# A third weight buffer on a third queue, and per-bank waits, in the second matrix product of two MLPs

### What does this kernel compute?

```python
def _layer(x, wqkv, qs, ksc, wo, lg, lb, w1, b1, w2, b2):
    ...
    x = x + o @ wo
    h = shift_token(x)
    mu = h.mean(-1, keepdims=True)
    var = h.var(-1, keepdims=True)
    h = (h - mu) / jnp.sqrt(var + 1e-05) * lg + lb
    h = h @ w1 + b1
    a, g = jnp.split(h, 2, axis=-1)
    h = a * jax.nn.gelu(g, approximate=False)
    x = x + h @ w2 + b2
    return x
```

### What does the change do?

The `w2` buffers become three. Step `j` uses buffer `j % 3`, loaded by the queue of SyncE, ScalarE or GpSimd. The first step of a half no longer waits for the last of the eight writes of the half before; its matmul into bank `c` waits for the write of bank `c`.

```diff
--- before.py
+++ after.py
@@ -1342,7 +1342,7 @@
             xt = self.sbuf(f"xt{l}", (128, NCH, MEGA), BF16, es)
             w1a = [self.sbuf(f"w1a{l}_{i}", (128, NCH, 128), BF16, es) for i in range(2)]
             w1g = [self.sbuf(f"w1g{l}_{i}", (128, NCH, 128), BF16, es) for i in range(2)]
-            w2b = [self.sbuf(f"w2b{l}_{i}", (128, HID), BF16, es) for i in range(2)]
+            w2b = [self.sbuf(f"w2b{l}_{i}", (128, HID), BF16, es) for i in range(3)]
             gout = self.sbuf(f"gout{l}", (128, MEGA), BF16, es)
             c12 = self.sbuf(f"c12_{l}", (2, H2), BF16, es)
             c2row = self.sbuf(f"c2row{l}", (1, H2), BF16, es)
@@ -1355,7 +1355,7 @@
 
             dw1a = [s.new_dma_sem(f"m{l}w1a{i}") for i in range(2)]
             dw1g = [s.new_dma_sem(f"m{l}w1g{i}") for i in range(2)]
-            dw2 = [s.new_dma_sem(f"m{l}w2{i}") for i in range(2)]
+            dw2 = [s.new_dma_sem(f"m{l}w2{i}") for i in range(3)]
             dmisc = s.new_dma_sem(f"mm{l}", group=True)
             t_b1 = s.dma("gpsimd", c2row[0:1, :], inp[f"b1row{l}"][:, :], dmisc, deps=gate)
             t_m2 = s.dma("gpsimd", misc2[:, :], inp["ones2row"][:, :], dmisc)
@@ -1372,7 +1372,8 @@
             t_stg2 = None
             t_c12done = None
             t_w1free = [None, None]
-            t_w2free = [None, None]
+            t_w2free = [None, None, None]
+            t_evc = [None] * NCH
             t_repread = None
             t_sqw = None
             t_smm = None
@@ -1588,17 +1589,20 @@
                 for half in range(2 if Nm > 512 else 1):
                     nn = min(Nm - 512 * half, 512)
                     for j in range(22):
-                        sl = j % 2
-                        l2 = s.dma("sync" if sl == 0 else "scalar", w2b[sl][:, :],
+                        sl = j % 3
+                        l2 = s.dma(("sync", "scalar", "gpsimd")[sl],
+                                   w2b[sl][:, :],
                                    self.w2bf[l][128 * j:128 * (j + 1), :], dw2[sl],
                                    deps=[t_w2free[sl], self.t_wcast]
-                                   + (gate if (mi == 0 and half == 0 and j < 2) else []))
+                                   + (gate if (mi == 0 and half == 0 and j < 3) else []))
                         for c in range(NCH):
                             deps = []
                             if c == 0 and j == 0:
-                                deps = [l2, t_h, t_ev]
+                                deps = [l2, t_h]
                             elif c == 0:
                                 deps = [l2]
+                            if j == 0:
+                                deps = deps + [t_evc[c]]
                             mm = s.add("tensor", lambda t, c=c, j=j, sl=sl, half=half, nn=nn, st=(j == 0), sp=(j == 21): t.matmul(
                                 P[c][:, 0:nn], w2b[sl][:, 128 * c:128 * (c + 1)],
                                 h_buf[:, j, 512 * half:512 * half + nn],
@@ -1612,6 +1616,7 @@
                             P[c][:, 0:nn], sb[f"b2_col{l}"][:, c:c + 1],
                             sb["X"][:, c, m0 + 512 * half:m0 + 512 * half + nn],
                             ALU.add, ALU.add), [t_stg2] if c == 0 else [ev])
+                        t_evc[c] = ev
                     if m0 + 512 * half <= HALO - 1 < m0 + 512 * half + nn:
                         ev = s.add("vector", lambda v: v.tensor_mul(
                             sb["X"][:, :, HALO - 1:HALO], sb["X"][:, :, HALO - 1:HALO],
```

### Where does the old version spend its time?

One profiled execution on the slowest core, in us unless ns is written; L12 is line 12 of the kernel. 1 busy time (PEld: TensorE's weight loads), 2 busy tenths in 40 slices (PEclk: granted clock), 3 DMA queues, 4 the chain that ended last, 5 costly groups with the idle time before them and its releaser, 6 DMA issues.

```text
span 11771.1 us, 79936 instructions; the slowest of 8 cores (11711.9 to 11771.1 us)
## 1 busy us (share of the span) xinstructions
PE 7000.0 (59%) x29322; PEld 2980.3 (25%) x29322; DVE 2984.9 (25%) x4764; ACT 1650.0 (14%) x2817; POOL 91.8 (1%) x137
## 2 busy tenths in 40 slices
PE   0488555443555555567678764555555667778731
PEld 0133212111222222223223222222222222223211
DVE  0011233333322322221211212323323221221234
ACT  0011111111222222110000100222222200000100
POOL 1000000000000000000000000000000000000000
PEclk9999777776555656566899987555555566989965
DMA  9402200001000000001222222000000001222221
GB/s 117 54 1 20 31 3 8 8 8 22 2 1 1 1 2 1 0 14 24 58 66 65 52 70 65 2 1 1 2 1 1 0 19 23 64 61 73 55 58 50
DMA packets 610364, 325.73 MB, mean 28 GB/s; under 512 B 489212, under 2 KB 541036, under 8 KB 608448
## 3 DMA queue, kind: packets, MB, share of 16 engines
q0 software_dynamic: 65056, 79.23, 5.6%
q1 hardware_dynamic: 310496, 137.55, 4.6%
q10 hardware_dynamic: 234432, 103.83, 3.5%
HBM read 374.31 MB, written 59.77 MB: 37 GB/s over the span
## 4 chain that ended last, share of the span: by engine, by line
PE 50%; DVE 22%; DMA 10%; issue 7%; ACT 6%; another core or an unknown queue 4%; DVEq 1%; ACTq 0%; POOL 0%; SPq 0%; POOLq 0%
PE M1b L1545 6%; PE M0b L1545 6%; DMA w2b<-w2bf 4%; DMA w1g<-w1bf 4%; PE kps L492 3%; PE vps L503 2%; PE M0b L1602 2%; PE M1b L1602 2%; PE p2b L753 2%; PE p2b L659 2%; PE p2b L638 1%; PE L0b L1124 1%; DMA x1t<-x1b 1%; PE L0b L1257 1%
## 5 line engine op out<-in xcount | busy, mean ns | idle before, releaser
L1602 PE MATMUL M0b<-hbuf,w2b 128*128 128x512 bf16 (+1 forms) x1760 | 409.2, 386 | 173.4 <-DMA w2b<-w2bf 121.8
L1545 PE MATMUL M0b<-xt,w1a 128*128 128x512 bf16 (+1 forms) x1760 | 450.8, 405 | 89.1 <-DVE xt L1504 69.1
L1545 PE MATMUL M1b<-xt,w1a 128*128 128x512 bf16 x1408 | 406.7, 441 | 77.1 <-DVE xt L1504 56.7
L1545 PE MATMUL M0b<-xt,w1g 128*128 128x512 bf16 (+1 forms) x1760 | 409.2, 378 | 58.3 <-DMA w1g<-w1bf 56.5
L492 PE MATMUL kps<-WkSb,X_g 128*128 128x512 bf16 x656 | 182.4, 428 | 425.7 <-DMA WvSb<-Wv 425.7
L1602 PE MATMUL M1b<-hbuf,w2b 128*128 128x512 bf16 x1408 | 352.6, 401 | 126.6 <-DMA w2b<-w2bf 84.7
L1578 DVE SCALAR_TENSOR_TENSOR hbuf<-M0b,gout 128x512 bf16<-128x512 f32 x220 | 143.4, 652 | 997.7 <-ACT gout L1570 985.9
L1545 PE MATMUL M1b<-xt,w1g 128*128 128x512 bf16 x1408 | 355.2, 398 | 19.2 <-DMA w1g<-w1bf 17.5
L1578 DVE SCALAR_TENSOR_TENSOR hbuf<-M1b,gout 128x512 bf16<-128x512 f32 x176 | 121.8, 692 | 869.0 <-ACT gout L1570 859.5
L1232 ACT ACTIVATE pt<-L0b,mrowH 128x512 bf16<-128x512 f32 (+1 forms) x320 | 213.7, 671 | 716.5 <-PE L0b L1229 614.4
L1232 ACT ACTIVATE pt<-L1b,mrowH 128x512 bf16<-128x512 f32 (+1 forms) x320 | 213.7, 671 | 667.6 <-PE L1b L1229 567.0
(11 more groups left out here) (371 smaller groups left out, 10957.7 us busy)
## 6 DMA issues: line engine op xcount, KB each, us to landing
w1a<-w1bf SPq DMA_DIRECT2D x198, 256.0 KB, 3.3
w1g<-w1bf ACTq DMA_DIRECT2D x198, 256.0 KB, 3.4
w2b<-w2bf SPq DMA_DIRECT2D x198, 256.0 KB, 2.6
w2b<-w2bf ACTq DMA_DIRECT2D x198, 256.0 KB, 2.6
w1bf<-w POOLq DMA_DIRECT2D x8, 2816.0 KB, 208.5
outT<-fin_o SPq DMA_DIRECT2D x32, 512.0 KB, 3.5
w2bf<-w POOLq DMA_DIRECT2D x8, 1408.0 KB, 278.7
X_g<-x_extT POOLq DMA_DIRECT2D x4, 2624.0 KB, 43.6
```

Of the source, the lines that this page charges most:

```text
L1545: mm = s.add("tensor", lambda t, banks=banks, wt=wt, half=half, fin=fin, nn=nn, st=(fin == 0): t.matmul(banks[half][:, 0:nn], wt[:, fin, : ...
L1602: mm = s.add("tensor", lambda t, c=c, j=j, sl=sl, half=half, nn=nn, st=(j == 0), sp=(j == 21): t.matmul(P[c][:, 0:nn], w2b[sl][:, 128 * c: ...
```

### How long did it take before?

| what | value |
| --- | --- |
| time, median of 2 runs | 11845.28 us (11835.47 to 11855.09) |
| the profiled execution: its own time, its span | 11772.66 us, 11771.1 us |
| TensorE, VectorE, ScalarE busy | 59%, 25%, 14% of the span |
| chain of work that ended last, by engine | PE 50%, DVE 22%, DMA 10% |
| the chain's share of loads of `w2`, of `w1`'s gate half | 4%, 4% |
| TensorE idle before the `w2` matmuls, until a load landed | 206.5 us, 230 times |
| the same, until VectorE had written `X` (line 1610) | 63.4 us, 9 times |
| one such write of a bank by VectorE | 0.75 us (median) |

### Faster or slower?

Run time went down by 2.0%.

The changed kernel took 11665.14 us (median of 13 runs) against 11879.15 us for the kernel before (median of 10 runs beside it), 214.0 us less. The ratio is 0.9799, with a 95% interval of 0.9733 to 0.9866: about 2.0% faster, and whether it is more or less than 2% stays open. The profiled execution took 11558.8 us with a span of 11557.2 us, 213.9 us less than the span before.

A forecast was written before the change was run, and what follows sets the result against it. The forecast took waits for weight loads to bound the second product: about 125 us from loads plus 17 us from writes, about 142 us, less 20 us for the clock, gave 11720 us, range 11610 to 11840 us.

The forecast's parts named there:

- The term of the loads: Second product, inside a half: a third buffer cuts 206 us of waits for loads to 80 us, gaining about 125 us.
- the forecast's 80 us: Second product: every third step still waits some 0.6 us for its GpSimd load, over 132 loads, 80 us left.
- The term of the writes: Nine boundaries between halves: the next half's first step runs under the writes, saving about 1.9 us each, 17 us.
- 20 us off: Second product: without gaps its granted clock comes nearer to 0.81, an estimated loss of 20 us.
- The slower outcome: First product: granted clock stays at 0.81 through most of it, some 250 us longer, near 11980 us; no chance of its own.

### Why the forecast had the right sign and half the size

The forecast was 11720 us, 125 us or 1.1% below the 11845 us from which it started, with a range of 11610 to 11840 us. The measured 11665.14 us lies in the range, but the kernel before took 11879.15 us beside it, so the gain was 214.0 us. Most of the difference is one term, that of the loads. A tile of tokens goes through the second product in two halves; a half has 22 steps, and a step is one load of 256 KB of `w2` and eight matmuls.

**The main cause.** The third weight buffer makes the kernel faster. With three buffers on three queues, and the wait between the halves left as it was, the kernel ran at 0.9802 of the time before, and the stage of the second product (nine tiles, median of the cores) fell from 1085.2 to 876.4 us. With the bank-by-bank waits alone it ran at 0.9960 and that stage fell by 18.2 us. The whole change gave 0.9799 and 223.6 us, close to the sum of the two. With three buffers fed by only the SyncE and ScalarE queues, and the bank-by-bank waits, it ran at 0.9747, so the third queue isn't the cause. This kernel and the one with the bank-by-bank waits alone differ in the number of buffers and in nothing else, and the stage took 831.6 us with three and 1067.0 us with two.

**What bounded the stage.** The forecast said that loads set the pace of the second product, because with two buffers a load starts only when the step two before it is done. That was right: TensorE's waits for these loads were 206.5 us before, 34.1 us with three buffers and the old wait between the halves, and 59.8 us with the whole change, where 25.7 us of them stand before the second halves of the tiles, which used to wait for VectorE's writes.

**The term of the loads was too small.** The forecast took 206 us as all that the loads cost, and 80 us of it as left over, so a gain of about 125 us; with three buffers and the old wait between the halves that stage gave 208.8 us. Both numbers of the term failed.

First, 206.5 us is not the whole price. The idle time counted before a matmul begins when the one before it ends. In a stream the next matmul starts before that end: one lasts 0.379 us (median), and the starts are 0.216 us apart where nothing waits. Each wait therefore costs about 0.379 - 0.216 = 0.163 us beside its idle time. For 230 waits that is 37 us, and 244 us in all before; with three buffers and the old wait, 34.1 + 53 x 0.163, 43 us. The difference, an estimate from these rows, is 201 us, near the 208.8 us measured. The starts of the matmuls in the traces say the same without an estimate: beyond 0.216 us after the matmul before them, the first matmuls of steps 1 to 21 came 236.1 us late in sum before and 41.0 us with three buffers and the old wait (17 full halves, median of the six cores whose trace has every matmul). What makes up the rest of the 208.8 us was not isolated. The forecast had the larger price in hand: its 2.33 us for a step, against 1.75 us without waits, makes 0.58 us for each of the 374 steps of the 17 full halves, 217 us. The Trainium skill, "TensorE: Matmul & The Clock Gate", sections "Single matmul latency" and "Back-to-back issue gap", gives by its formulas 379 ns for one matmul of 512 columns and, for isolated matmuls, about 216 ns between starts at full clock. The trace has both figures. For a sustained stream with weight loads between the matmuls the second section gives about 131 ns, and there the trace differs: 114 such matmuls without a wait, in the kernel with three buffers on two queues, took 24.63 us, 216 ns each.

Second, the GpSimd loads cost less than forecast. The forecast took 3.9 us to land, from a load that reads float32 and writes bfloat16, plus the hand-over, 4.1 us in all, and 0.6 us of wait for each of 132 loads. The plain copy landed in 2.9 us (median), and the chain shows 0.48 us from the end of the step to its issue and 0.14 us from landing to the matmul: 0.48 + 3.01 + 0.14 = 3.63 us, against two steps of 1.73 us. That is about 0.2 us of idle time, not 0.6. With the lost overlap it is 0.4 us in that stretch, where three steps take 5.6 us and 24 x 0.216 = 5.2 us would do. Over the 17 full halves of the kernel after, on those six cores, the steps that read GpSimd's buffer came 33.8 us late in sum, 0.28 us each, and those of the other two buffers together 5.4 us. There are also 126 GpSimd loads, seven in each of 18 halves, and not 132. The kernel that gave these loads to the other two queues spent 764.1 - 735.6 = 28.5 us less in its 18 halves; this is what is left of the forecast's 80 us.

**The term of the writes was a little small.** Running the first step of a tile's second half under VectorE's eight writes was put at 1.9 us for each of nine boundaries between halves, 17 us. Alone it saved 18.2 us of the stage. In the whole change the gap between halves fell by (68.5 - 34.3) / 9 = 3.8 us each, and the first step behind it grew by some 0.9 us, so it saved about 2.9 us each, 26 us. The forecast used the eight matmuls of a step at full clock, 1.90 us; after the 7 us in which TensorE waited for the eight writes, in the kernel before, the granted clock was 0.57 over the next 4 us, and that first step took 3.47 us.

The kernel before at one boundary: the step in the chain of waits (start us, us, what), then two stretches (busy time and count of PE, PEld, DVE, ACT and POOL, then granted clock, DMA share, GB/s):

```profile
5699.20 3.47 PE M0b L1602 x8
...
5692.00:5699.00 7.00, 0.19 (x1) 0.00 (x0) 5.95 (x8) 0.00 (x0) 0.00 (x0) 0.76 0.12 37
5699.00:5703.00 4.00, 3.80 (x11) 1.46 (x12) 0.06 (x1) 0.00 (x0) 0.00 (x0) 0.57 0.00 0
```

**The clock was no source of the gain.** In the first tile of layer 0 the granted clock of the second product was 0.93 before and 0.92 after, while the stretch shrank from 123.4 to 97.6 us. Over all nine tiles it was 0.91 before and 0.92 after (median of the cores, from the clock records of the traces). The forecast took 20 us off because the denser second product would run nearer to 0.81; that did not show. The stretches from the first weight load to the last write, same columns, kernel before:

```profile
5638.60:5762.00 123.40, 86.96 (x352) 33.44 (x352) 12.01 (x16) 0.00 (x0) 0.00 (x0) 0.93 0.33 94
```

Kernel after:

```profile
5643.90:5741.50 97.60, 82.80 (x345) 34.45 (x352) 12.01 (x16) 0.00 (x0) 7.51 (x14) 0.92 0.43 119
```

**The slower outcome did not come.** The forecast's rival was that without the gaps the granted clock would stay near 0.81 through most of the first product, the one with `w1`. Over seven tiles, normalisation and first product took 1729.3 us before and 1736.1 us after, at a granted clock of 0.905 in both (medians of the cores). On the slowest core one tile of layer 1 was slower after, kernel before and kernel after, normalisation and first product, same columns:

```profile
10510.20:10761.10 250.90, 202.62 (x830) 73.41 (x830) 63.96 (x66) 37.44 (x50) 0.00 (x0) 0.91 0.21 47
```

```profile
10334.40:10604.10 269.70, 222.42 (x814) 76.88 (x830) 63.93 (x65) 37.44 (x50) 0.00 (x0) 0.82 0.19 43
```

That tile was 18.8 us longer at 0.82. That the denser second product caused it is not shown, and the traces do not bear it out: in the kernel before, the tile ahead of this one took 259.7 us at 0.86 on the slowest core, and in the kernel with three buffers on two queues, whose second product was the shortest, the clock records show no stretch at 0.81 on any core. The profiles are of one execution of each.

In sum, between the slowest core of the one profile and that of the other (cores 7 and 6), the second product gave 1092.7 - 873.5 = 219.2 us, the seven tiles of first product took 18.4 us back, and the rest of the program, which the change does not touch, differed by 13.1 us; the span fell by 213.9 us. The forecast had 142 us and 20 us. That its 20 us lie near the 18.4 us is chance: it took them off for the second product, and in the median of the cores the first product lost 6.8 us.

### What carries over to other kernels?

Where two buffers make a chain of load and compute, compare the load and its hand-over with the compute time of the steps in between: here 2.6 us against one step of 1.73 us, so a third buffer paid and 3.5 us of room hid the load. Put it on the queues that are already in use before you take one that issues later: a queue adds nothing to the time that a load has, and here the two queues in use spent 28.5 us less in the halves than the three. When you price waits before pipelined matmuls, add to the idle time what is lost of the overlap, here 0.16 us for each wait.

### What did the runs show of the hardware that was not expected?

A load issued by GpSimd landed nearly as fast as one by SyncE or ScalarE (2.9 against 3.0 and 2.7 us in the same kernel), but GpSimd issued it late. The chain has 0.48 us from the end of the step that freed the buffer to the issue, against 0.02 + 0.03 us before a load of another queue:

```profile
6798.59 0.02 issue
6798.62 0.03 issue
6798.65 2.72 DMA w2b<-w2bf
```

These are lines of the chain of the kernel before (start us, us, what). Over the full halves of the kernel after, the issue came 0.54 us after the end of that matmul's record for GpSimd and 0.08 us for the other two (medians). The Trainium skill, "DMA: Bandwidth & Descriptors", section "Issuing engines are not separate DMA queues", says that transfers of all issuing engines end up on the same 16 DMA engines and that spreading them saves only the time to initiate them. The kernel with three buffers and two queues is in line with it: its waits for loads were 46.1 us, against 59.8 us with three queues.
